# Keys and values of layer 1's cross-attention computed in layer 0's token routing and passed through DRAM

**Trace summary.** How to read it: one execution, slowest core, us unless ns; L and a number is a source line. 1 busy time by engine, 2 the same in 40 slices (tenths; PEclk the granted TensorE clock), 3 DMA queues, 4 the chain that set the end, 5 groups by cost and what they waited for, 6 DMA issues and landing times. The chain is left out here.

```text
span 3507.4 us, 59258 instructions
## 1 busy us (share of the span) xinstructions
PE 2882.1 (82%) x21574; PEld 2244.0 (64%) x21575; DVE 2247.4 (64%) x3999; ACT 1525.1 (43%) x2532; POOL 676.2 (19%) x640
## 2 busy tenths in 40 slices
PE   4999877777655599999688889699999998276896
PEld 3777655555455488888577778466666665155785
DVE  4555567777634211111389998699999998787542
ACT  1333344343311122222255555488888887188000
POOL 0111112332346200000332220211111110000600
PEclk9999988888855799999899999799999999599998
DMA  3000341111132444444311110000000000044444
GB/s 114 1 1 1 101 142 55 55 48 54 37 129 95 148 142 143 143 144 142 108 45 35 37 37 1 26 14 14 13 14 13 11 14 4 38 184 187 164 148 166
DMA packets 109966, 260.13 MB, mean 74 GB/s; under 512 B 15040, under 2 KB 52928, under 8 KB 101056
## 3 DMA queue, kind: packets, MB, share of 16 engines
q1 hardware_dynamic: 91712, 204.85, 17.2%
q0 software_dynamic: 18048, 52.45, 4.5%
HBM read 169.17 MB, written 88.08 MB: 73 GB/s over the span
## 5 line engine op out<-in xcount | busy, mean ns | idle before, releaser
L1764 DVE TENSOR_SCALAR e_low<-bank 128x2048 f32<-128x2048 f32 x128 | 293.0, 2289 | 37.2 <-PE bank L1636 34.1
L1158 ACT ACTIVATE cx_h<-bank,c_b 128x256 f32<-128x256 f32 x288 | 121.0, 471 | 409.1 <-PE bank L1113 409.1
L1113 PE MATMUL bank<-cx_zT,cx_w 128*128 128x256 f32 x1152 | 262.0, 381 | 2.1 <-DMA cx_w<-cw_dram 1.2
L1124 PE MATMUL bank<-c_w,cx_h 128*128 x1152 | 260.4, 379 | 0.0
L1588 ACT ACTIVATE e_low<-e_low 128x2048 f32<-128x2048 f32 x128 | 245.1, 1915 | 2.1
L1585 ACT ACTIVATE e_low<-e_low 128x2048 f32<-128x2048 f32 x128 | 243.5, 1902 | 0.0
L1113 PEld LDWEIGHTS bank<-cx_zT,cx_w 128*128 128x128 f32 x1152 | 219.8, 191 | 32.7 <-DMA cx_w<-cw_dram 1.6
L2130 PE MATMUL bank<-f_wout,fd_q 128*128 128x256 f32 x1024 | 223.6, 382 | 20.6 <-DVE fd_q L2149 20.6
L1124 PEld LDWEIGHTS bank<-c_w,cx_h 128*128 128x128 f32 x1152 | 213.4, 190 | 26.1
L2130 PEld LDWEIGHTS bank<-f_wout,fd_q 128*128 128x128 f32 x1024 | 196.2, 192 | 47.9 <-DVE fd_q L2149 20.8
L1765 DVE TENSOR_SCALAR e_high<-bank 128x1536 f32<-128x1536 f32 x128 | 223.7, 1748 | 0.0
(11 more groups left out here) (362 smaller groups left out, 6691.3 us busy)
## 6 DMA issues: line engine op xcount, KB each, us to landing
cx_w<-cw_dram SPq DMA_DIRECT2D x72, 512.0 KB, 3.5
hidden<-fu_h SPq DMA_DIRECT2D x32, 1024.0 KB, 3.9
fd_h<-hidden SPq DMA_DIRECT2D x32, 1024.0 KB, 4.8
cx_rows<-expert_rows SPq DMA_DIRECT2D x72, 256.0 KB, 3.5
slot_y<-cx_y POOLq DMA_DIRECT2D x72, 256.0 KB, 2.5
X<-x_dram SPq DMA_DIRECT2D x4, 2048.0 KB, 16.2
g_cT<-ctxT_dram SPq DMA_DIRECT2D x32, 256.0 KB, 5.5
queries<-g_qT SPq DMA_DIRECT2D x32, 256.0 KB, 6.1
```

What stands on the lines that cost most here:

```text
L1113: last = nc.tensor.matmul(H[k][f // 2][:, (f % 2) * GROUP_ROWS:(f % 2 + 1) * GROUP_ROWS], w1[k][:, c, f * P:(f + 1) * P], zT[k][:, c, :], ...
L1124: last = nc.tensor.matmul(Y[k][:, n * D:(n + 1) * D], h[k][:, f, n * P:(n + 1) * P], w2[:, bass.ds(e, 1), f, :].rearrange("p o d -> p (o d ...
L1158: nc.scalar.activation(h[k][:, f, :], H[k][f // 2][:, (f % 2) * GROUP_ROWS:(f % 2 + 1) * GROUP_ROWS], ACT.Gelu, bias=b1[:, bass.ds(e, 1), ...
L1764: nc.vector.tensor_scalar(flat(low[n % RING][:]), HEADS4.rearrange("p r s -> p (r s)"), -1.0, 0.0, ALU.mult, ALU.max).then_inc(neg_ready, 1)
```

**Old kernel.**

| | before |
|---|---|
| time, median of 3 runs | 3504.4 us (3504.32 to 3506.44) |
| the profiled execution | 3509.09 us, its span 3507.4 us |
| PE busy | 2882.1 us (82%) |
| DVE busy | 2247.4 us (64%) |
| ACT busy | 1525.1 us (43%) |
| POOL busy | 676.2 us (19%) |
| routing, first logits to the last scatters | about 971 to 1162 us of the span |
| cross-attention | about 2242 to 2960 us of the span |
| DMA | 260.13 MB, mean 74 GB/s |

**Computes.**

```python
# layer 0, mixture of experts, its routing
logits = einsum('th,eh->te', x, router_w)
topk_logits, topk_idx = top_k(logits, 2);  probs = softmax(topk_logits)

# layer 1, cross-attention: 16 heads of 16 features, ctx_1024 is an input
def stablemax(x):
    s = where(x >= 0, x + 1.0, 1.0 / (1.0 - x));  return s / sum(s, -1)
q = layernorm(x) @ Wq.T + bq
k = ctx_1024 @ Wk.T + bk          # depends on inputs alone
v = ctx_1024 @ Wv.T + bv          # depends on inputs alone
attn = stablemax(einsum('bhqd,bhkd->bhqk', q, k) / sqrt(16))
x = x + einsum('bhqk,bhkd->bqhd', attn, v) @ Wo.T + bo
```

**Modification.**

`route_tokens` becomes `route_and_project`. In each of its 16 groups TensorE, after the ranks, also makes keys and values of two batches from `ctxT`; ScalarE writes the keys (four activations per batch, masked and with bias) and the values into double-buffered tiles, and SyncE stores them to two new DRAM tensors, 512 KB of keys and 512 KB of values per batch. In `layer1_stablemax` the matmuls for keys and values, VectorE's `e_kT` and ScalarE's `e_vx` are gone; SyncE loads both per batch in their place, where it loaded 256 KB of context. The four fills of `vx` and the loads of `ewk`, `ewv` and `emask` move along.

```diff
@@ route_tokens -> route_and_project
+        cT = [sb(f"cT{k}", [P, DC, S]) for k in range(2)]
+        kT = [sb(f"kT{k}", [P, 2, DC, S]) for k in range(2)]
+        vx = [sb(f"vx{k}", [P, TB, XH, 32]) for k in range(2)]
+        K, V = bank[DC + 3], bank[DC + 4]
         def _(sp):
             for dst, src in LOADS: ...
+            for dst, src in ((wk, "ewk"), (wv, "ewv"), (ecols, "ecols"), (emask, "emask")):
+                sp.dma_start(dst[:], d[src]).then_inc(x_in, 16)
+            for b in range(2):
+                sp.dma_start(cT[b][:], d["ctxT"][b]).then_inc(c_in[b], 16)
             for dst, src in ((s["w2"], "cw2"), (s["b1"], "cb1"), (s["b2"], "cb2")): ...
+            for b in range(B):
+                sp.wait_ge(k_ready, 2 * DC * (b + 1))
+                sp.dma_start(t["keys"][b], kT[b % 2][:].rearrange("p e c s -> p (e c s)")).then_inc(k_out[b % 2], 16)
+                sp.wait_ge(v_ready, b + 1)
+                sp.dma_start(t["values"][b], vx[b % 2][:].rearrange("p n h e -> p (n h e)")).then_inc(v_out[b % 2], 16)
+                if b + 2 < B:
+                    sp.wait_ge(v_raw, b + 1)
+                    sp.dma_start(cT[b % 2][:], d["ctxT"][b + 2]).then_inc(c_in[b % 2], 16)
...
         def _(pe):
+            def keys(b):
+                pe.wait_ge(c_in[b % 2], 16 * (b // 2 + 1))
+                if b:
+                    pe.wait_ge(k_ready, 2 * DC * b)
+                for e in range(DC):
+                    for c in range(DC):
+                        last = nc.tensor.matmul(K[:, e * S:(e + 1) * S], wk[:, c, e * P:(e + 1) * P], cT[b % 2][:, c, :], ...)
+                last.then_inc(k_raw, 1)
+            def values(b):
+                if b:
+                    pe.wait_ge(v_ready, b)
+                for n in range(TB):
+                    for c in range(DC):
+                        last = nc.tensor.matmul(V[:, n * D:(n + 1) * D], cT[b % 2][:, c, n * P:(n + 1) * P], wv[:, c, :], ...)
+                last.then_inc(v_raw, 1)
             for i in range(N):
                 if i + 1 < N:
                     turn(i + 1)
                 logits(i)
                 if i:
                     ranks(i - 1)
+                for b in range(B // N * i, B // N * (i + 1)):
+                    keys(b)
+                    values(b)
             ranks(N - 1)
...
         def _(act):
+            def keys(b):
+                act.wait_ge(k_raw, b + 1)
+                if b > 1:
+                    act.wait_ge(k_out[b % 2], 16 * (b // 2))
+                for e in range(2):
+                    for c in range(DC):
+                        nc.scalar.activation(kT[b % 2][:, e, c, :], K[:, c * S:(c + 1) * S], ACT.Identity, bias=bkm[:, e, c:c + 1], scale=emask[:, e:e + 1]).then_inc(k_ready, 1)
+            def values(b):
+                act.wait_ge(v_raw, b + 1)
+                if b > 1:
+                    act.wait_ge(v_out[b % 2], 16 * (b // 2))
+                nc.scalar.activation(vx[b % 2][:, :, :, 0:XD], V[:].rearrange(...), ACT.Copy).then_inc(v_ready, 1)
+            turned(0)
+            for i in range(N):
+                if i + 1 < N:
+                    turned(i + 1)
+                for b in range(B // N * i, B // N * (i + 1)):
+                    keys(b)
+                    values(b)
@@ layer1_stablemax
         def _(sp):
             for b in range(B):
                 if b > 1:
-                    sp.wait_ge(v_raw, b - 1)
-                sp.dma_start(cT[b % 2][:], d["ctxT"][b]).then_inc(c_in[b % 2], 16)
+                    sp.wait_ge(sc_raw, QUADS4 * (b - 1))
+                sp.dma_start(kT[b % 2][:].rearrange("p e c s -> p (e c s)"), t["keys"][b]).then_inc(k_in[b % 2], 16)
+                if b > 1:
+                    sp.wait_ge(pv_raw, QUADS4 * (b - 1))
+                sp.dma_start(vx[b % 2][:].rearrange("p n h e -> p (n h e)"), t["values"][b]).then_inc(v_in[b % 2], 16)
...
         def _(pe):
                     if quad == 1:
-                        if known(b + 1):
-                            keys(b + 1)
                         if known(b - 1):
                             weighted(b - 1, 3)
...
                     if quad == 3:
                         if known(b - 1):
                             by_feature(b - 1)
-                        if known(b + 1):
-                            values(b + 1)
                         if known(b):
                             weighted(b, 1)
...
         def _(dve):
                     if quad == 1:
-                        if known(b + 1):
-                            keys(b + 1)
                         if known(b - 1):
                             weighted(b - 1, 3)
```

More of the change, by code:

```diff
@@ L831 @@
 EX, EF = 8, 512
+XH = 16
+XD = D // XH
+SIDE_COLS = 2 * DC * S
 EFC = EF // P
@@ L850, in layer0_experts, with route_and_project @@
              "rows": nc.dram_tensor("expert_rows", (EX * EXPERT_ROWS, D), FP).ap()}
-        route_tokens(nc, t, d, bank, s)
+        route_and_project(nc, t, d, bank, s)
         run_experts(nc, t, d, bank, s)
-def route_tokens(nc, t, d, bank, s):
+def route_and_project(nc, t, d, bank, s):
     ctx = ExitStack()
@@ L878, in route_tokens @@
         zero = sb("zero", [P, GROUP_TILES, D])
+        wk, wv, ecols, emask, bkm = sb("wk", [P, DC, D]), sb("wv", [P, DC, D]), sb("ecols", [P, 3, DC]), sb("emask", [P, 2]), sb("bkm", [P, 2, DC])
+        cT = [sb(f"cT{k}", [P, DC, S]) for k in range(2)]
+        kT = [sb(f"kT{k}", [P, 2, DC, S]) for k in range(2)]
+        vx = [sb(f"vx{k}", [P, TB, XH, 32]) for k in range(2)]
         (w_in, big_in, zero_set, z_ready, zT_raw, zT_ready, lg_raw, lg_ready, steps, both_ready, past_ready, rank_raw, slot_ready, total_raw, last_ready, exp_ready, zero_out) = (
             sem(n) for n in ("w_in", "big_in", "zero", "z", "zT_raw", "zT", "lg_raw", "lg", "steps", "both", "past", "rank_raw", "slot", "total", "last", "exp", "zero_out"))
+        x_in, bkm_ready, padded, k_raw, v_raw, k_ready, v_ready = (sem(n) for n in ("x_in", "bkm", "padded", "k_raw", "v_raw", "k", "v"))
+        c_in, k_out, v_out = [[sem(f"{n}{k}") for k in range(2)] for n in ("c_in", "k_out", "v_out")]
+        K, V = bank[DC + 3], bank[DC + 4]
         sent = [sem(f"sent{k}") for k in range(RING)]
@@ L899, in _ @@
             sp.wait_ge(zero_out, 16 * EX)
+            for k in range(2):
+                sp.wait_ge(k_out[k], 16 * B // 2)
+                sp.wait_ge(v_out[k], 16 * B // 2)
             sp.wait_ge(big_in, 48)
@@ L903, in _ @@
         def _(pool):
+            for k in range(2):
+                nc.gpsimd.memset(vx[k][:, :, :, XD:32], 0.0).then_inc(padded, 1)
+            pool.wait_ge(padded, 2)
+            for k in range(2):
+                nc.gpsimd.memset(vx[k][:, :, :, XD:XD + 1], 1.0).then_inc(padded, 1)
             nc.gpsimd.memset(zero[:], 0.0).then_inc(zero_set, 1)
@@ L940, in ranks @@
                 nc.tensor.matmul(RANK[:, 0:TT * EX], ones[:], past[i % 2][:, 0:TT, :].rearrange("p n e -> p (n e)"), start=False, stop=True).then_inc(rank_raw, 1)
+            def keys(b):
[4 more added lines that the diff above has]
+                    for c in range(DC):
+                        last = nc.tensor.matmul(K[:, e * S:(e + 1) * S], wk[:, c, e * P:(e + 1) * P], cT[b % 2][:, c, :], start=c == 0, stop=c == DC - 1)
+                last.then_inc(k_raw, 1)
[4 more added lines that the diff above has]
+                    for c in range(DC):
+                        last = nc.tensor.matmul(V[:, n * D:(n + 1) * D], cT[b % 2][:, c, n * P:(n + 1) * P], wv[:, c, :], start=c == 0, stop=c == DC - 1)
+                last.then_inc(v_raw, 1)
             pe.wait_ge(w_in, 16 * len(LOADS))
             turn(0)
+            pe.wait_ge(x_in, 64)
             for i in range(N):
@@ L954, in _, with turned @@
         def _(act):
-            for i in range(N):
+            def turned(i):
                 if i > 1:
@@ L960, in _ @@
                     nc.scalar.activation(zT[i % 2][:, c, :], H[c][:], ACT.Copy).then_inc(zT_ready, 1)
+            def keys(b):
[9 more added lines that the diff above has]
+                    act.wait_ge(v_out[b % 2], 16 * (b // 2))
+                nc.scalar.activation(vx[b % 2][:, :, :, 0:XD], V[:].rearrange("p (n h e) -> p n h e", n=TB, h=XH), ACT.Copy).then_inc(v_ready, 1)
+            turned(0)
+            act.wait_ge(x_in, 64)
+            act.wait_ge(bkm_ready, 2)
+            act.wait_ge(padded, 4)
+            for i in range(N):
[4 more added lines that the diff above has]
+                    values(b)
             act.wait_ge(last_ready, 1)
@@ L1014, in _ @@
             normalise(0)
+            dve.wait_ge(x_in, 64)
+            for e in range(2):
+                nc.vector.tensor_scalar(bkm[:, e, :], ecols[:, 1, :], emask[:, e:e + 1], None, ALU.mult).then_inc(bkm_ready, 1)
             for i in range(N):
@@ L1512, in layer1_stablemax @@
         sb = lambda n, shape, dt=FP: ctx.enter_context(nc.sbuf_tensor("e_" + n, shape, dt))
-        XH, QUADS4, RING = 16, 4, 3
```

(39 more changed lines are left out.)

**Forecast.** It took the clip-and-scores loop to bound the cross-attention (21 us less) and TensorE, replacing GpSimd, to bound routing (32 us more): net +11 us, 3516 us, range 3485 to 3570.

**After the run.** About level: a run takes 0.50% more time than it did.

The changed kernel takes 3525.0 us (median of 8 runs, 3520.3 to 3526.1) against 3506.9 us of the kernel before (8 runs, 3504.3 to 3508.9): ratio 1.0050, 95% interval 1.0039 to 1.0061, so 18 us slower. The two profiled executions lie nearer to each other, 3522.03 against 3509.09 us, because the profiled execution of the changed kernel is among its fastest and that of the kernel before is the slowest of its own.

What follows compares the result with a forecast made beforehand.

Steps and rivals of the forecast that it cites:

- The cross-attention gains 0.5 us a batch: Layer 1's cross-attention: 0.25 us less in the keys' quad, 0.15 in the values', 0.1 in the third; 16 us over 32.
- the loop of scores and clip: Cross-attention quad: scores need the previous clip, the clip needs the scores; without e_kT about 5.27 us instead of 5.52.
- About 5 us less at the start of the stage: Start of layer 1's cross-attention: 5 us saved, besides the 16 us in its batches, 21 us less in all.
- TensorE takes over from GpSimd: Routing's 16 groups: GpSimd's scatter issues set 10.6 us each; TensorE then needs some 12.3 us, 27 us more in all.
- 5 us for stores and half clock: Routing: about 5 us more for stores that meet the scatters and for groups not wholly at full clock.
- The stores meet the scatters: Routing: stores meeting the scatters cost time, counted in about 5 us together with groups not wholly at full clock.
- The loads of 1 MB a batch are light: Cross-attention: loading 1 MB a batch is light beside the busy engines; no time was added for it.
- The strongest other side: Routing: full clock from the first groups, GpSimd's 10.6 us nearly hides the rest; only 8 us more, 3491 us; no separate chance.

**Why the prediction was right in sum and wrong in its terms.**

The main cause of the outcome: the removed matmuls had kept TensorE's clock up in the cross-attention. Without them it is empty for 2.2 us in the second quad of heads and for 1.8 to 2.0 us in the fourth, and in 20 of 30 batches the granted clock fell to the lower level for 3.4 us, within 1.7 us behind one of these gaps; each such batch took 23.0 to 23.4 us instead of 21.7. Idle matmuls in both gaps, with everything else of the change kept, brought the kernel from 3525.0 to 3487.5 us; half as many, four in each gap, to 3492.7 us. Without the change it takes 3504 to 3507 us.

- *The forecast of 3516 us, 11 us slower, in a range of 3485 to 3570*: measured 3525.0, 18 us slower. The direction and the range held, and that is luck: the cross-attention with its start came out 11 us slower where 21 us less were forecast, the routing 3 to 7 us slower where 32 us were, and the two errors, of 32 us and of 25 to 29 us, cancelled.
- *The cross-attention gains 0.5 us a batch, 16 us, because the loop of scores and clip hides most of the removed work*: right wherever the clock is full. Undisturbed batches went from 22.17 to 21.68 us (0.49), the quad of the keys from 5.52 to 5.22; the quad of the values hardly moved (5.42 to 5.41, forecast 0.15 less), and the third gained more than the forecast 0.1 (5.96 to 5.79). The terms given for the loop of clip and scores, 2.29, 1.75 and about 1.4 us, add up to 5.44 us and not to the 5.27 of the forecast; VectorE's two clips start 2.20 us apart, so they overlap a little, and the measured 5.22 is near the forecast all the same. What failed is the step that took the full clock of the kernel before for granted: 30 batches took 683.8 us where 650.4 (30 x 21.68) were to be had, 33 us given back to the drops of the clock, so that these 30 batches are +18.7 us and not -15. I had asked about the clock only in the routing, where work is added, and not where it is taken away.
- *About 5 us less at the start of the stage*: 6.9 us less up to its second batch.
- *Routing: TensorE takes over from GpSimd, with 12.3 us a group instead of 10.6, 27 us, and 5 us for stores and half clock; 32 us in all*: the step that TensorE takes over holds, and every size in it was wrong. The traces show +3.1 us, and with the routing's part of the change alone the kernel took 7.4 us more in medians (5 to 12 us by its interval). In 169 us of the new routing TensorE is busy for 157, and nearly all of its idle time is 8.4 us of waits for loads of the context and 2.7 us for the keys' hand-over. But TensorE's own work in a group fell from 6.0 to about 3.0 us at the full clock, not 3.5, and the four sets took 7.6 us with the hand-overs in them, where 7.6 and another 1 were forecast (with 3.5 these make 12.1, not 12.3). So a group is 10.64 us long, and 11.2 to 11.7 in every second one, with the wait for the context. And a group of before was not 10.6 us: its steady ones alternate between 10.4 and 11.7 us, since VectorE waits 1.12 us for scatters in every second one. Two groups took 22.1 us before and take 21.9 to 22.4 us now, so that the new work costs almost nothing. The clock that rises with the work is what made room: it was right that it would be full (0.97).
- *The stores meet the scatters*: the DMA engines are 93% busy at 334 GB/s in the routing, and TensorE waits 9.2 us in all for the context there. Those waits lengthen every second group, to no more than the old one had. Whether the stores make the loads late was not separated.
- *The loads of 1 MB a batch are light*: right. Without them in the steady part the changed kernel took 3522.7 us, the same (ratio to the kernel before 1.0050 with and without).
- *The strongest other side, a routing that grows by only 8 us and gives 3491 us*: the routing did just that or better. The time did not follow, because of the clock in the other stage; with the gaps filled it does (3487.5).

What stays open: how the drops pick their batches, two of three here, and whether the length of a gap alone counts or also how busy TensorE is around it. The runs show only that every one of them came behind a gap of 1.9 to 2.2 us, that not every gap had one, and that with gaps of 0.97 to 1.22 us there was none.

**What to carry to other kernels.**

Work that is taken off TensorE can cost time, if it leaves gaps in a stage that ran at the full clock: before removing it, ask what fills its place, and look at the granted clock of the stage from which work is taken as well as of the one that gets it. When the clock drops, spread the matmuls that are left over the gaps, or fill the gaps with matmuls that nothing reads; in this kernel the spreading counted for more than the amount (eight in one place 3522.3 us, eight in two places 3492.7, sixteen in two places 3487.5). And a stage at half clock with TensorE waiting has more room for new matmuls than its busy share says, since the old ones shrink when the new ones come: in the same 169 us the busy time grew from 96 to only 157 us, although the matmuls added there take 112 us.

**What the runs showed of the hardware that was not expected.**

- The drops to half clock came behind gaps of only 1.9 to 2.2 us between stretches of dense matmuls, with TensorE busy 490 to 543 of 600 us. With TensorE busy 541 of 600 us and gaps of 0.97 to 1.22 us there was no drop.
- Where a drop falls follows the gap: with the fourth quad's gap left, always in the first quad; with the second quad's left, always in the third.
- The DMA engines ran at 93% and 334 GB/s for 169 us with scatters, stores and loads mixed, and within a group GpSimd went on issuing a scatter every 1.26 us, as before.
